# A mixture of experts after banded attention: the experts' tiles are listed four times instead of twice, with one region of rows for each expert, and GpSimd writes all modulated rows

## The edit

- `xs` has one region for each expert over all 4096 tokens, and places run on from part to part (`run`, `basec` without the half).
- Tiles are listed four times, after each part: `LISTS = (0, 8, 24, 40, 72)`. List 0 has 8 tiles, list 1 has 16, list 2 has 16, list 3 has 32: 72 tiles in all. The first three lists take only full tiles, of which there are enough whatever the counts, and remember what is used; list 3 takes the rest. Lists 2 and 3 first take the rows of the first half's tokens, so that these are complete after tile 48 (`N0`).
- Lists 0 and 1 are worked out by VectorE beside the router (`all_listed`), list 2 in six pieces in turns 0 to 5 of the loop, between them the choice of part 3 in four pieces, list 3 in six pieces in turns 10 to 15. `ranked(3)` and `place(3)` stand at turn 9 instead of turn 1.
- SyncE waits for a list and its part's dispatches where its tiles begin (`listed(k)`), and writes the padding rows once, ahead of tile 23.
- GpSimd: `in_step` goes away. In part 3 there is a scatter after every second dispatch.
- All modulated rows are written by GpSimd, row tile by row tile (`row_modulated`: subtract and multiply, multiply, add, each waits for the one before), the first 24 in attention's turns, one chain of `refined` for every four row tiles in one piece. VectorE's `normal_rows` and `modulated` and the tiles `hn2` go away; TensorE transposes rows of `h_all`, and ScalarE only copies. Two of the small matmuls and two VectorE copies at the start go away. VectorE signals new statistics after every four row tiles (seven times by the end of attention instead of twice).
- Merge: `FROM` is 65 instead of 52, so the first combined row tile comes in turn 67; the rest follow after the last tile. SyncE's fetch of the first half stands behind all loads of tiles, and each chunk's second fetch waits for its own store. The loops are unrolled (`R = 24`, `LOOPS = 1`).

```diff
@@ the constants @@
-SPARE = NE - 1
+SPARE = NE
-NFH = TH * TOPK // FT + SPARE
-NF = 2 * NFH
-CAP = TH + FT
-HR = NE * CAP + SPARE * FT
+LISTS = (0, 8, 24, 40, 72)
+NL = len(LISTS) - 1
+NF = LISTS[-1]
+NB = LISTS[-1] - LISTS[-2]
+N0 = LISTS[-2] + NE
+CAP = T + FT
+ROWS = NE * CAP + SPARE * FT
...
-            LOOPS = 3
-            FROM = LOOPS * R + 4
-            GATED_BY = NF - FROM
+            LOOPS = 1
+            FROM = 65
+            RANKED = 9
+            LISTED = RANKED + 1
+            PAD_AT = LISTS[2] - 1
+            CHOSEN = 36
+            GATED = CHOSEN + 2
@@ attention, GpSimd and VectorE @@
-                    if 0 <= t - EARLY < 3:
-                        refined(e, 0, 0, 4 * NH, t - EARLY)
-                    n = t - (EARLY + 3)
-                    if 0 <= n < 2 * NH:
-                        normal(2 * n, 2 * n + 2)
-                    if 2 * NH <= n < 4 * NH:
-                        token_modulated(e, n // 2 - NH, n % 2)
-                    if t == NT - 1:
-                        for k in range(3):
-                            refined(e, 1, 4 * NH, NT - 4, k)
+                    g, part = t // 4 - 2, t % 4
+                    if g >= 0:
+                        if part == 0:
+                            refined(e, g)
+                        for n in ((), (0,), (1, 2), (3,))[part]:
+                            row_modulated(e, 4 * g + n)
...
-                    if n == 4 * NH - 1 or t == NT - 2:
+                    if t == NT - 2 or t < NT - 2 and n >= 0 and n % 4 == 3:
                         kept(e)
                         e.sem_inc(v_gs, 1)
...
+            def row_modulated(e, n):
+                mine, b = h_all[:, n, 0:D], n // TPB
+                e.tensor_scalar(mine, x_all[:, n + 1, :], mv2[:, n, 0:1], rstd2[:, n:n + 1], ALU.subtract, ALU.mult).then_inc(p_mu, 1)
+                e.wait_ge(p_mu, 2 * n + 1)
+                e.tensor_tensor(mine, mine, cb_bc[:, b, :], ALU.mult).then_inc(p_mu, 1)
+                e.wait_ge(p_mu, 2 * n + 2)
+                e.tensor_tensor(mine, mine, sb_bc[:, b, :], ALU.add).then_inc(p_h2, 1)
@@ GpSimd behind attention @@
+                refined(e, NG - 2)
+                residual(e, NI, 0)
+                for n in range(NT - 8, NT - 4):
+                    row_modulated(e, n)
                 v_tr.wait(e, NI - 1, 1)
                 e.memset(padt[:, :, 0:D], 0.0).then_inc(p_pad, 1)
...
-                residual(e, NI, 0)
...
                 e.tensor_copy(w1_all[:, :, FF:], bias_all[:, :, :]).then_inc(p_bias, 1)
-                for part in range(2):
-                    token_modulated(e, NH, part)
-                for k in range(3):
-                    refined(e, 2, NT - 4, NT, k)
+                refined(e, NG - 1)
+                for n in range(NT - 4, NT):
+                    row_modulated(e, n)
...
-                m = 0
+                sent = 0
                 for p, (first, end) in enumerate(PARTS):
                     routed(e, p)
                     for r in range(2 * first, 2 * end):
-                        in_step(m)
                         dispatch(e, r // 2, r % 2)
-                        m += 1
-                        if p == len(PARTS) - 1:
-                            in_step(m)
-                            scatter(r - 2 * first)
-                            m += 1
-                for j in range(2 * (end - first), NF):
-                    in_step(m)
+                        if p == len(PARTS) - 1 and r % 2 == 1:
+                            scatter(sent)
+                            sent += 1
+                for j in range(sent, NF):
                     scatter(j)
-                    m += 1
@@ SyncE @@
+                def listed(k):
+                    e.wait_ge(v_fin, k + 1)
+                    e.wait_ge(d_x[k], 16 * 2 * (PARTS[k][1] - PARTS[k][0]))
...
-                pads(0)
                 e.wait_ge(v_fin, 1)
...
+                listed(0)
                 for j in range(HGS):
                     e.dma_start(hg[j][:, :], xs[bass.ds(early[j], P), :]).then_inc(d_g[j], 16)
                 for j in range(HGS, NF):
-                    if j == 3 * HGS:
-                        pads(1)
-                    if j == NFH:
-                        e.wait_ge(v_fin, 2)
-                        e.wait_ge(d_pad[1], 16 * (1 + NE))
-                        e.wait_ge(d_x[1], 16 * 2 * TPB * 2)
+                    if j == PAD_AT:
+                        pads()
+                    if j == LISTS[-2]:
+                        e.wait_ge(d_pad, 16 * (1 + NE))
+                    if j in LISTS:
+                        listed(LISTS.index(j))
                     load(j)
-                    if j == FROM + 2:
-                        landed(e, NFH + 1)
-                        for c in range(NCH):
-                            fetch(e, 0, c)
                 for u in range(HGS):
                     e.wait_ge(d_g[u], 16 * ((NF - u + HGS - 1) // HGS))
+                landed(e, N0)
+                for c in range(NCH):
+                    fetch(e, 0, c)
                 for c in range(NCH):
                     store(e, 0, c)
-                e.wait_ge(d_out, 16 * NCH)
                 landed(e, NF)
                 for c in range(NCH):
+                    e.wait_ge(d_out[c], 16)
                     fetch(e, 1, c)
@@ VectorE @@
-                for g in range(1, NG):
-                    if NH < g != 6:
-                        modulated(e, g)
-                    if NH < g + NH < NG:
-                        if g + NH == NG - 1:
-                            e.wait_ge(p_nr, 3 * 14)
-                        normal_rows(e, g + NH)
-                    if g == 4:
-                        place(e, 0)
-                    if g >= 2:
-                        token_scores(e, g - 2)
+                for g in range(2, NG):
+                    token_scores(e, g - 2)
                     for p in range(len(PARTS)):
                         if g == last_group(p) + 2:
                             choose_both(e, p)
-                    if g == 6:
-                        place(e, 1)
-                        counted(0)
-                        finish(0)
-                        modulated(e, g)
+                        if g == last_group(p) + 3:
+                            place(e, p)
+                            all_listed(p)
...
-                choose_both(e, len(PARTS) - 1)
                 gathered(0, 4)
 
                 def turn(i, u, left):
-                    if isinstance(i, int) and i == 0 and u == 3:
-                        counted(1)
-                        finish(1)
-                        e.wait_ge(v_fin, 2)
+                    j = i * R + u
+                    if j < 4:
+                        listed(2, j)
+                        choose(e, len(PARTS) - 1, j // 2, j % 2 == 1)
+                    elif j < 6:
+                        listed(2, j)
+                    if LISTED <= j < LISTED + 6:
+                        listed(3, j - LISTED)
...
-                    if isinstance(i, int) and i == 0 and u == 1:
+                    if j == RANKED:
                         place(e, len(PARTS) - 1)
+                        counted()
                     if u % 2 == 1:
                         result(i, u - 1)
...
+                    if j > FROM + 1:
+                        finished(j - FROM - 2)
...
+                for n in range(NF - FROM - 2, NT // 2):
+                    finished(n)
                 for c in range(NCH + 1):
                     if c < NCH:
                         scaled(e, c)
```

330 lines of the change are left out of this document (163 added, 167 removed).

## What the kernel has to compute

```python
mod = (_silu(L0_c) @ L0_wmod).reshape(4, 6, 1, -1)     # sa, ca, ga, sb, cb, gb
h = _layernorm(x) * (1 + ca) + sa
x = x + ga * attention(h)        # 16 heads of 8, band |i - j| <= half, then Wfc
h = _layernorm(x) * (1 + cb) + sb
score = relu(h @ rw1 + rb1) @ rw2 + rb2                # 8 experts
gate = softmax(score of the 2 highest, 0 elsewhere)
for e in range(8):
    out = out + gate[:, e:e + 1] * (relu(h @ W1[e] + b1[e]) @ W2[e] + b2[e])
x = x + gb * out
```

## Where the time went without the edit

| | |
|---|---|
| runs before | 520.83 us median of 3 (520.2 to 522.73) |
| profiled execution | 520.48 us, of which the span is 518.7 us |
| PE busy | 456.1 us (88%) |
| DVE busy | 380.6 us (73%) |
| ACT busy | 368.3 us (71%) |
| POOL busy | 328.7 us (63%) |
| mean granted TensorE clock | 0.956 |
| indirect DMAs of POOL | 64 dispatches (63.4 us busy), 78 scatters (76.2 us busy) |

### One profiled run, no edit

The page is one execution under the profiler, slowest core; times in us unless marked ns, Lnnn a source line. Parts: engine busy times, 40 slices in busy tenths (PEclk is TensorE's granted clock), DMA queues, the critical chain, the costliest instruction groups (busy, mean ns, idle before and its releaser), DMA issues.

```text
span 518.7 us, 17625 instructions
## 1 busy us (share of the span) xinstructions
PE 456.1 (88%) x5492; PEld 366.9 (71%) x5493; DVE 380.6 (73%) x998; ACT 368.3 (71%) x1545; POOL 328.7 (63%) x452
## 2 busy tenths in 40 slices
PE   6997999999999999999989993078999999999937
PEld 5565777776767777777654441068999999999937
DVE  6778999999999999999954674056454555578704
ACT  3677999999999999999966661034566665698720
POOL 5984655555556787877564377777777775545540
PEclk9999999999999999999999996568999999999977
DMA  8472111111111141141052022153343326323226
GB/s 202 128 223 80 43 46 37 36 38 43 44 44 42 47 142 34 44 121 35 3 181 35 12 77 64 51 118 79 94 109 100 90 85 210 91 72 102 81 81 197
DMA packets 64505, 43.58 MB, mean 84 GB/s; under 512 B 9246, under 2 KB 60230, under 8 KB 64298
## 3 DMA queue, kind: packets, MB, share of 16 engines
q1 hardware_dynamic: 58634, 33.02, 23.3%
q0 software_dynamic: 4544, 9.38, 5.3%
q10 hardware_dynamic: 1248, 0.20, 0.2%
HBM read 26.93 MB, written 15.64 MB: 82 GB/s over the span
## 4 chain that ended last, share of the span: by engine, by line
PE 44%; ACT 20%; DVE 17%; issue 9%; POOL 5%; DMA 2%; SPq 0%; DVEq 0%; ACTq 0%; POOLq 0%
ACT pr L1041 20%; PE pAm L1861 13%; DVE nmax L1107 8%; PE pSpm L1869 7%; PE pScm L1869 6%; PE pAm L1459 5%; POOL xs L1586 3%; DVE prT L1115 2%; PE pS L1069 2%; DVE oT L948 1%; PE pSpm L1466 1%; DMA x_all<-in_L_attn_x 1%; PE pO L903 1%; DVE stat L1339 1%; PE pScm L1474 1%
## 5 line engine op out<-in xcount | busy, mean ns | idle before, releaser
L1041 ACT ACTIVATE pr<-pS,nmax 128x152 f32<-128x152 f32 x512 | 192.0, 395 | 9.9 <-DVE nmax L1107 9.9
L1672 ACT ACTIVATE act<-pAm,w1t 128x128 f32<-128x128 f32 x312 | 89.8, 377 | 76.7 <-PE pAm L1861 76.3
L1041 ACT ACTIVATION_READ_ACCUMULATOR pr<-pS,nmax 128x1 f32 x512 | 109.5, 214 | 0.0
L1618 POOL DMA_INDIRECT y_scr<-ys,si x78 | 76.2, 977 | 44.8 <-PE pAm L1861 25.8
L1069 PE MATMUL pS<-kT,qbd 64*128 64x152 f32 x1024 | 100.6, 315 | 1.1 <-ACT pr L1041 0.8
L1107 DVE TENSOR_REDUCE nmax<-pS 128x4 f32<-128x608 f32 x128 | 96.3, 752 | 1.9 <-PE pS L1073 1.3
L1861 PE MATMUL pAm<-hgT,w1t 128*128 128x128 f32 x624 | 85.0, 281 | 2.1 <-DVE w1t L1728 2.1
L1115 DVE STREAM_TRANSPOSE prT<-pr 128x640 f32<-128x640 f32 x96 | 81.1, 845 | 4.5
L1069 PEld LDWEIGHTS pS<-kT,qbd 64*128 64x128 f32 x1024 | 71.7, 186 | 15.8 <-ACT pr L1041 1.1
L1861 PEld LDWEIGHTS pAm<-hgT,w1t 128*128 128x128 f32 x624 | 78.3, 197 | 2.4 <-DVE w1t L1728 2.2
L1586 POOL DMA_INDIRECT xs<-h_all,pos_i x64 | 63.4, 990 | 21.6 <-issue 17.4
(11 more groups left out here) (279 smaller groups left out, 694.5 us busy)
## 6 DMA issues: line engine op xcount, KB each, us to landing
vrep<-v_scr SPq DMA_DIRECT2D x132, 64.0 KB, 2.0
hg<-xs SPq DMA_DIRECT2D x78, 65.0 KB
h_all<-y_scr SPq DMA_DIRECT2D x16, 256.0 KB, 5.0
v_scr<-h_all SPq DMA_DIRECT2D x8, 256.0 KB, 2.7
out<-h_all SPq DMA_DIRECT2D x16, 128.0 KB
x_all<-in_L_attn_x SPq DMA_DIRECT2D x3, 512.0 KB, 7.1
w_all<-in_L_ffn_W SPq DMA_DIRECT2D x2, 768.0 KB, 4.7
w_all<-in_L_ffn_W SPq DMA_DIRECT2D x3, 512.0 KB, 6.1
```

Source lines behind the costliest of these rows:

```text
L1041: e.activation(pr[:, hg, q * WIN + EDGE:q * WIN + EDGE + SPAN], scored(j, gi)[:, lo:lo + SPAN], ACT.Exp, bias=nmax[:, k:k + 1], scale=-1.0 ...
L1618: e.indirect_dma_start(out=y_scr, out_offset=bass.IndirectOffsetOnAxis(ap=si[:, j:j + 1].bitcast(U32), axis=0), in_=ys[j % R // 2][:, j % ...
L1672: e.activation(ac(u)[:, k, :], pU[u % W][:, k, :], ACT.Relu, bias=w1t[u // 2 % 4][:, u % 2, FF + D + k:FF + D + k + 1]).then_inc(a_up.sem, 1)
```

## Measured

New time over old: 0.968, so faster.

The kernel after takes 503.98 us (median of 4 runs, 503.5 to 506.3), the kernel before 521.07 beside it: a ratio of 0.968, 95% interval 0.964 to 0.972. Forecast were 505.6 with a range of 500.5 to 514. The profiled execution has a span of 501.7 us and 1.8 around it. A second measurement of the same kernel gave 505.04 (ratio 0.969, 0.967 to 0.972).

A forecast was written before the change was run, and what follows sets the result against it. TensorE was taken as the bound from the first expert matmul. Its end 20.9 us earlier (475.8), half 0's +9.7, 1.2 to the fetch and 16.33 behind it gave a span of 503.5, median 505.6, range 500.5 to 514.

The forecast's parts named there:

- Start and attention: Attention: five new VectorE waits before signalling statistics, 0.32 us each, make it 1.6 us longer.
- GpSimd in attention: Moved row work in attention's turns costs nothing: 26.9 of 27.3 us filled per four turns, 2.4 us of cover left.
- From attention to the first dispatch: GpSimd's queue of moved rows and chains delays the first dispatch to 296.15 us, against 293.98 before.
- First expert rows: Part 1's last dispatch starts 1.3 us later; TensorE does seven half tiles, then restarts 6.1 us behind it, at 343.25.
- Experts: TensorE's expert matmuls take 131.85 us plus 0.7 from the restart and end at 475.8, 20.9 us earlier.
- GpSimd's queue: 136 indirect DMAs at pace p = 1.27 us would end at 470.8, ahead of TensorE, so the last scatter follows the last tile.
- Half 0: Merge of the first half: six chunks of 1.63 us remain behind the last tile, adding 9.7 us to the path.
- (b): Rival: TensorE stands still at list 3 or tile 23 for 2 to 6 us, run about 509; chance 0.17.
- (c): Rival: GpSimd's chain is shorter than counted, to the bound of the positions, 2.6 us less, 503; chance 0.12.
- (d): Rival: all eight tiles of list 0 run before list 1, run 497.2 us; chance 0.03.
- (a): Rival: GpSimd's queue becomes the bound, deciding from p = 1.37, slower than before from 1.49; chance 0.04.
- (e): Rival: GpSimd falls behind in attention, a row taking 2.07 us instead of 1.83, run about 509; chance 0.05.

The follow-up runs named there:

- row_plus: Kernel after with a fourth, superfluous 128x128 GpSimd operation for each row tile that GpSimd modulates; 514.10 us.
- before_split: Kernel before with only its second list cut into six pieces over VectorE's turns 3 to 8; 520.25 us, ratio to before 1.000.
- slow_queue: Kernel after with one small GpSimd operation and its wait ahead of each of the 136 indirect DMAs; 509.69 us, ratio to before 0.983.
- merge_early: Kernel after with half 0 fetched at the load of tile 66, gate weights at tile 28, first combine at turn 62; 502.04 us, ratio to before 0.965.
- two_edits: Kernel after with tile 8 to 11 transposes put off, registers of tiles 8 to 15 read beforehand, half 0's merge moved forward; 496.49 us, ratio to before 0.953.
- no_head: Kernel after, but SyncE also waits for the second part's dispatches before loading the first tile; 516.72 us, ratio to before 0.994.
- head_reordered: Kernel after with TensorE's transposes of tiles 8 to 11 and VectorE's copies of them put off to the end of turn 4; 504.39 us.

## Looking back

### Why the prediction was right

*Start and attention.* Predicted: +1.6. Attention is 1.40 longer (217.65 to 219.05 between TensorE's first and last L911, L914 before), and the waits cost 0.32 each as the earlier trace rows said. Not predicted: its first score matmul stands at 41.05 instead of 42.61. The kernels with the same code there have it between 41.03 and 42.48, so the 1.6 is no effect of the change that these runs could show.

*GpSimd in attention: nothing, by a narrow cover.* Right: no wait for qbd in after, and row_plus used the cover up at once.

*From attention to the first dispatch.* Rows done at 293.05 + 1.6 predicted, at 292.8 measured; 1.56 of that is the earlier start. From the last row to the dispatch I took 1.5, and it was 0.9: GpSimd didn't wait for the positions, so only two small operations remain. The first dispatch came 2.5 earlier than predicted.

*First expert rows.* 41.0 from the first dispatch to the last of part 1 predicted, 41.1 measured. The seven half tiles were right to the tile. The restart took 6.9, not 6.1: a load behind a register read costs 1.36, not 1.0 (tiles 8 and 9 land 1.4 apart). The nearest row had been the padding DMAs, at 1.02 each with a register read of their own.

*Experts.* 132.6 from the restart to the end predicted, 133.6 measured; 0.8 of the difference is the wait for w1t. TensorE's end came 20.9 earlier by the forecast and 21.5 measured (496.7 to 475.2), but this agreement is in part luck: counted from the first dispatch the forecast was 23.1 and the result 21.1, and the first dispatch, 2.5 earlier than predicted, made up for it. The split doesn't hold either. I gave 6.7 to the head start and 3.7 to the lists in pieces. Taken away one at a time, the tiles are worth 11.25 and the head start 11.2, together more than the 21.1 that all of it gained. The step that failed is "The standstill goes because lists 2 and 3 are cut into six pieces over six turns". In the kernel before, cutting does remove the wait, and with about 4 us at its price (before_split). In the kernel after there is a second list in the same turns, and without the head start VectorE makes TensorE wait 4.3 us, more than before, though the lists are cut. With the head start VectorE has three of the six pieces of list 2 and three of the four pieces of the last choice behind it before TensorE goes on from the stop, and one wait of 0.8 is left. Whether the cutting is needed beside the head start is open: the kernel after with its lists in one piece was not run. My count of VectorE's lag covered list 3 alone. And the forecast named a second wait for w1t as a sign of being wrong; there is one, of 0.8 us.

*GpSimd's queue.* p was taken as 1.27. Up to the point where the queue catches up with the results (453.29), 120 steps took 159.6 us; less the 2.4 that slow_queue's expectation takes off for the steps between parts, that is 1.31 a step. Its own bound for the last scatter, 359.2 + 87 x 1.31 = 473.2, is 5.5 us ahead of the real one: so it followed the results, as predicted. This also answers the rule about VectorE's copies: no issue of after kept GpSimd busy for longer than 1.33 us. slow_queue put the point where it decides between 1.31 and 1.40, and I had 1.37. SyncE's eight padding DMAs took 8.5 us from 359.18, and no tile of after waited for its rows behind them.

*Half 0.* +9.7 predicted; six chunks at 1.46 are 8.8. Half 0 is ready at 484.5, the fetch comes 1.2 later as predicted. The combine's second operation overlaps the first more than the earlier trace rows let me see. The mechanism is shown by merge_early: two of the six chunks moved and half of a third, and 3.1 of the fetch gained. From the fetch to the end it is 16.0, against 16.33 in the earlier trace rows.

Of the rivals, (b) came out as 0.8 us instead of 2 to 6, at w1t as it said; (c) by its size, though for another reason; (d) was excluded by the program order, as seven half tiles show; what (a) and (e) name came only when slow_queue and row_plus brought it about. (d)'s own sum gives 497.5, not 497.2. In the sum the first dispatch (-2.5) and the chunks (-0.9) were too late, the tail 0.3 too long, and restart and experts (+0.8, +1.0) too early: a span of 501.7 instead of 503.5. The mechanism of the gain and of the tail is the predicted one; that the sum is within 2 us owes something to errors of opposite sign.

### What to carry to other kernels

Ask of a stop what else it lets happen: tiles done ahead of TensorE's stop for part 1, and the stop itself, gave VectorE time for its lists, and cutting the lists without them left waits of 4.3 us. Where two dependent stages overlap only by program order, look at which instruction of the next part stands ahead of work that is ready, and then at how its loads are issued behind the wait; reordering alone moved the last result by 1.7 us and the run not at all, together with registers read beforehand it moved by 4.8 us. And work that was hidden beside a long stage must be moved forward when that stage shrinks, or it comes out at its end.

### What the runs showed of the hardware

*TensorE's clock can fall in one execution and not in another, at the same place.* Stretches of TensorE (us, busy, granted clock, DMA share, GB/s) behind attention, in after and in two_edits, whose instructions there are the same:

```profile
260.00:263.00 3.00, 1.93 (x28) 1.00 0.64 186
263.00:266.00 3.00, 2.78 (x78) 1.00 1.06 335
266.00:269.00 3.00, 3.00 (x9) 1.00 0.34 93
```
```profile
260.00:263.00 3.00, 1.93 (x28) 1.00 0.43 138
263.00:266.00 3.00, 2.78 (x69) 0.62 1.06 350
266.00:269.00 3.00, 3.00 (x13) 0.50 0.47 127
```

TensorE was busy for 1.93 of the 3 us ahead in both. In two_edits it went down to 1.2 GHz, eight matmuls of L911 took 1.92 instead of 1.08, and GpSimd's last residual waited 3.66 for ScalarE instead of 0.40: the first dispatch came 3.3 us later. The same is seen in attention's first steps (0.66 from 50 to 55 us in no_head, merge_early and row_plus, 1.00 in after), at about 1.5 us. These two places go with the latest first dispatches among kernels with the same code up to there (295.94 in merge_early, 297.24 in two_edits, against 293.65 in after). They don't explain all: head_reordered's stands at 295.12 with a clock of 1.00 at both. The Trainium skill (TensorE: Matmul & The Clock Gate, Part 1: The HAM clock gate) says that the number of slow matmuls at a kernel's start differs from run to run; the trace shows it in the middle of a kernel too. Of TensorE's waits for w1t, before's 2.06 at 359 was followed by a lower clock, no_head's 1.63 and 1.19 by none (1.00 from 353 to 400).

*An indirect DMA is priced by what stands around it.* An added operation of 0.20 us with its wait made the pace longer by only 0.08 (1.27 to 1.35): the idle time ahead of an issue fell from 0.30 to 0.17 beside it.
